# Row maxima issued from GpSimd, value products in two bursts, transposed units reordered

## The diff under test

The DMA of the row maxima is issued by GpSimd's program in place of SyncE's: in the first and last group of a sequence inside `modulate`, in the second between the two splits, in the third behind the scaling of the output weights. The value products are made behind units 1 (key tiles 0 and 1) and 4 (key tiles 2 and 3) in place of all behind unit 3, and wait once for all exponentials of their group. The transposed units follow the order of key tiles 0 0 0 1 0 1 3 2 2 1 3 1 in place of 0 0 0 0 1 1 1 1 2 2 3 3; their widths are 512, 384, 2x256 and 2x128 columns.

```diff
--- before.py
+++ after.py
@@ -58,8 +58,8 @@
 
     PAIR_LISTS = [(h,) for h in range(GH)], [(h, h + 1) for h in range(0, GH, 2)]
     S_UNITS = [(heads, qt) for qt in reversed(range(NT)) for heads in PAIR_LISTS[(qt + 1) * P * 2 <= SEQ]]
-    T_UNITS = [(heads, kt) for kt in range(NT) for heads in PAIR_LISTS[KT_W[kt] * 2 <= SEQ]]
-    T_ENDS = [sum(kt <= last for _, kt in T_UNITS) for last in range(NT)]
+    T_ALL = [[(heads, kt) for heads in PAIR_LISTS[KT_W[kt] * 2 <= SEQ]] for kt in range(NT)]
+    T_UNITS = [T_ALL[kt].pop(0) for kt in (0, 0, 0, 1, 0, 1, 3, 2, 2, 1, 3, 1)]
     NS, NTU = len(S_UNITS), len(T_UNITS)
     S_BANKS, T_BANKS = 4, 2
     assert NS == NTU and NS % S_BANKS == 0 and NTU % T_BANKS == 0
@@ -270,6 +270,7 @@
         s_maxt_mm = sem("maxt_mm")
         s_maxt_out = sem("maxt_out")
         s_max_in = sem("max_in")
+        s_max_seen = sem("max_seen")
         s_t_mm = sem("t_mm")
         s_exp_done = sem("exp_done")
         s_pv_mm = sem("pv_mm")
@@ -443,12 +444,6 @@
                         keep(1 - par, "k", k_parts, k_scr, b + 1)
                     if g == 3 and kind in (FIRST, MID):
                         stack_k(1 - par, b + 1)
-                    if has(kind, g, 1):
-                        m, mg, mpar = n - 1, (g - 1) % GROUPS, par if g else 1 - par
-                        sp.wait_ge(s_maxt_out, m + 1)
-                        sp.dma_start(q_rep[mpar][PROD:ROWS, mg * GH:(mg + 1) * GH, :],
-                                     max_t[:, mg % 2, :])\
-                            .then_inc(s_max_in, 16)
                     if g == 1 and kind in (FIRST, MID):
                         keep(1 - par, "q", q_parts, q_scr, b + 1)
                     if g == 3 and kind != FIRST:
@@ -512,7 +507,7 @@
             pool.iota(pad_no[:, :], pattern=[[P, MAX_TILES]], base=TOP * TOKENS + 1, channel_multiplier=1,
                       allow_small_or_imprecise_dtypes=True).then_inc(s_iota_made, 1)
 
-            def modulate(ln, b, dst, shift):
+            def modulate(ln, b, dst, shift, between=None):
 
                 pool.wait_ge(s_ln_var[ln], b + 1)
                 pool.tensor_tensor(rstd[:, :], var_eps[:, :], neg_half[:, :], ALU.pow).then_inc(s_ln_rstd[ln], 1)
@@ -524,6 +519,8 @@
                 pool.wait_ge(s_ln_normed[ln], b + 1)
                 if ln == "ln1" and isinstance(b, int) and b == 0:
                     pool.wait_ge(s_first_out, 1)
+                if between is not None:
+                    between()
 
                 pool.wait_ge({"ln1": s_ht_mm, "ln2": s_h2t_mm}[ln], met(b))
                 if ln == "ln2":
@@ -571,21 +568,39 @@
                 for g in range(GROUPS):
                     n = b * GROUPS + g
 
+                    def maxima():
+
+                        m, mg, mpar = n - 1, (g - 1) % GROUPS, par if g else 1 - par
+                        apart(pool, m + 1)
+                        pool.wait_ge(s_maxt_out, m + 1)
+                        pool.sem_inc(s_max_seen, 1)
+                        pool.dma_start(q_rep[mpar][PROD:ROWS, mg * GH:(mg + 1) * GH, :],
+                                       max_t[:, mg % 2, :]).then_inc(s_max_in, 16)
+
                     if has(kind, g, 1):
                         split_max(n - 1, (g - 1) % 2)
                     if g == 0 and kind in (FIRST, MID):
                         if isinstance(b, int) and b == 1:
                             pool.wait_ge(s_mod_rest_in, 16)
-                        modulate("ln1", b + 1, h1[:, :, :], SA)
+                        modulate("ln1", b + 1, h1[:, :, :], SA, between=maxima if has(kind, g, 1) else None)
+                    elif g == 0 and has(kind, g, 1):
+                        maxima()
                     if g == 1 and kind in (FIRST, MID):
                         split("q", q_parts, q_rest, b + 1)
+                    if g == 1 and has(kind, g, 1):
+                        maxima()
+                    if g == 1 and kind in (FIRST, MID):
                         split("k", k_parts, k_rest, b + 1)
                     if g == 2 and kind != FIRST:
                         pool.wait_ge(s_att_mm, met(b - 1))
                         pool.tensor_tensor(wo_ga[:, :], wo_sb[:, :], mod_row(b - 1, GA), ALU.mult)\
                             .then_inc(s_woga_made, 1)
+                    if g == 2 and has(kind, g, 1):
+                        maxima()
                     if g == 3 and kind != FIRST:
-                        modulate("ln2", b - 1, h2[:, :, :], SB)
+                        modulate("ln2", b - 1, h2[:, :, :], SB, between=maxima if has(kind, g, 1) else None)
+                    elif g == 3 and has(kind, g, 1):
+                        maxima()
 
             pool.wait_ge(s_mod_near_in, 16)
             pool.wait_ge(s_weights_in, 5 * 16)
@@ -1202,8 +1217,8 @@
 
             def values(n, b, par, g, slot, kt):
 
-                pe.wait_ge(s_exp_done, n * NTU + T_ENDS[kt])
                 if kt == 0:
+                    pe.wait_ge(s_exp_done, (n + 1) * NTU)
                     pe.wait_ge(s_o_out, met(n))
                     if g == 0:
                         pe.wait_ge(s_v_out, b + 1)
@@ -1227,8 +1242,8 @@
                             shifted(n - 2, pt, gt, u)
                         if kind != TAIL:
                             scores(n, b, par, g, u)
-                        if u == 3 and has(kind, g, 3):
-                            for kt in range(NT):
+                        if u in (1, 4) and has(kind, g, 3):
+                            for kt in ((0, 1) if u == 1 else (2, 3)):
                                 values(n - 3, b if g == 3 else b - 1, pp, gp, (g - 3) % 2, kt)
                         if u == 2 and g == 1 and ahead:
                             qk("q", wq_sb, b + 1)
```

## The computation

```python
h = layernorm(x) * (1 + ca) + sa
q = (h @ Wq).reshape(b, t, 16, 8) * 8 ** -0.25
k = (h @ Wk).reshape(b, t, 16, 8) * 8 ** -0.25
v = (h @ Wv).reshape(b, t, 16, 8)
dot = einsum('bqhd,bkhd->bhqk', q, k)
dot = where(causal, dot, -inf)
attn = softmax(dot, axis=-1)
x = x + ga * (einsum('bhqk,bkhd->bqhd', attn, v).reshape(b, t, 128) @ Wo)
h = layernorm(x) * (1 + cb) + sb
x = x + gb * experts(h)
```

## The kernel as it stood

| | |
|---|---|
| Time, median of 3 runs | 690.04 us (684.79 to 692.27) |
| The profiled execution's own time | 689.43 us |
| Its span | 687.4 us |
| TensorE matmul busy (PE) | 581.0 us (85%) |
| TensorE weight load busy (PEld) | 415.8 us (60%) |
| DVE busy | 436.7 us (64%) |
| ScalarE busy (ACT) | 365.5 us (53%) |
| GpSimd busy (POOL) | 262.4 us (38%) |
| Mean granted TensorE clock | 0.915 of full |

### One profiled run, no edit

The page is one execution under the profiler, slowest core; times in us unless marked ns, Lnnn a source line. Parts: engine busy times, 40 slices in busy tenths (PEclk is TensorE's granted clock), DMA queues, the critical chain, the costliest instruction groups (busy, mean ns, idle before and its releaser), DMA issues. The chain is left out here.

```text
span 687.4 us, 16878 instructions
## 1 busy us (share of the span) xinstructions
PE 581.0 (85%) x4924; PEld 415.8 (60%) x4925; DVE 436.7 (64%) x1734; ACT 365.5 (53%) x821; POOL 262.4 (38%) x379
## 2 busy tenths in 40 slices
PE   4369999999979999999999993569999999999910
PEld 1125555555444465555555542469999999999910
DVE  5776978779775787788788765724444444444328
ACT  1025765657654665666666550235555555555533
POOL 5040233324322322323221301047777667767510
PEclk9657999999997997999999997679999999999975
DMA  5576043061340340440610003801111111111267
GB/s 162 164 219 151 16 117 86 27 144 37 88 117 4 78 114 14 99 105 9 149 49 2 17 3 88 293 24 48 46 49 46 46 46 50 46 42 50 42 170 208
DMA packets 38924, 56.11 MB, mean 82 GB/s; under 512 B 7096, under 2 KB 30648, under 8 KB 37728
## 3 DMA queue, kind: packets, MB, share of 16 engines
q1 hardware_dynamic: 30096, 43.95, 24.6%
q0 software_dynamic: 4544, 9.32, 4.6%
q10 hardware_dynamic: 4224, 2.10, 1.0%
HBM read 39.79 MB, written 15.16 MB: 80 GB/s over the span
## 5 line engine op out<-in xcount | busy, mean ns | idle before, releaser
L940 DVE CUSTOM_DVE_ANT_0 masked_s<-s_ps,mask_s 128x256 bf16<-128x256 f32 (+3 forms) x512 | 224.8, 485 | 74.8 <-PE s_ps L1183 66.5
L660 ACT ACTIVATE work<-t_ps 128x512 f32<-128x512 f32 (+2 forms) x384 | 192.5, 530 | 134.7 <-PE t_ps L1199 132.7
L1197 PE MATMUL t_ps<-rep 75*128 75x256 bf16 (+3 forms) x512 | 146.4, 313 | 21.0 <-DMA rep<-max_t 9.0
L1183 PE MATMUL s_ps<-rep 72*128 72x256 bf16 (+3 forms) x512 | 138.6, 317 | 12.5 <-issue 10.0
L1082 DVE TENSOR_TENSOR work<-s_ps,work 128x512 f32<-128x512 f32 x71 | 49.1, 692 | 111.4 <-PE s_ps L1352 111.4
L1199 PE MATMUL t_ps<-mask_t,ident_b 128*128 128x128 bf16 x512 | 105.5, 225 | 0.0
L601 POOL DMA_INDIRECT work<-h_scr,token_i x71 | 71.6, 1008 | 65.3 <-issue 27.8
L1197 PEld LDWEIGHTS t_ps<-rep 75*128 75x128 bf16 x512 | 50.2, 100 | 66.6 <-ACT work L660 35.4
L608 POOL DMA_INDIRECT y_scr<-work,pair_i x71 | 70.1, 987 | 27.8 <-ACT work L721 23.4
L1352 PE MATMUL t_ps<-work,rep 128*128 128x128 f32 x568 | 79.0, 283 | 0.9 <-ACT work L711 0.5
L1211 PE MATMUL pv_ps<-work,v_aug 128*9 128x512 f32 (+3 forms) x1024 | 78.4, 448 | 0.0
(11 more groups left out here) (189 smaller groups left out, 750.4 us busy)
## 6 DMA issues: line engine op xcount, KB each, us to landing
rep<-q_scr SPq DMA_DIRECT2D x21, 384.0 KB
rep<-k_scr SPq DMA_DIRECT2D x7, 1152.0 KB
rep<-in_L_ffn_w SPq DMA_DIRECT2D x2, 2048.0 KB, 11.9
rep<-y_scr SPq DMA_DIRECT2D x16, 256.0 KB, 5.3
q_scr<-split_area SPq DMA_DIRECT2D x24, 128.0 KB, 2.4
k_scr<-split_area SPq DMA_DIRECT2D x24, 128.0 KB, 8.1
mod_rows<-mod_scr SPq DMA_DIRECT2D x1, 2304.0 KB, 8.8
h_scr<-h SPq DMA_DIRECT2D x8, 256.0 KB, 2.3
```

The source lines that it names most:

```text
L660: act.activation(probs[:, slot, heads[0]:heads[-1] + 1, KT_AT[kt]:KT_AT[kt] + KT_W[kt]], t_ps[u % T_BANKS][:, 0, 0:len(heads) * KT_W[kt]] ...
L940: ins = dve.tensor_tensor_reduce(masked_s[:, u % S_BANKS, i * w:(i + 1) * w], s_ps[u % S_BANKS][:, 0, i * w:(i + 1) * w], mask_s[:, SEQ - ...
L1183: ins = pe.matmul(at, q_rep[par][0:PROD, hd, qt * P:(qt + 1) * P], k_rep[par][0:PROD, hd, 0:w], start=True, stop=True)
L1197: pe.matmul(at, k_rep[par][0:ROWS, hd, kt * P:(kt + 1) * P], q_rep[par][0:ROWS, hd, kt * P:SEQ], start=True, stop=True)
```

## Forecast, written ahead of the run

TensorE was taken to set the pace in attention, with only stalls to save. Terms of -13 (bursts and order), -10 (queue) and +7 (late issue) gave -16 us, taken as -13 since stalls partly move: 677 us, range 661 to 692.

## Measured

Run time went up by 4.0%.

| | before | after |
|---|---|---|
| Time, median | 685.79 us (680.23 to 692.27, 6 runs) | 711.65 us (708.53 to 716.9, 6 runs) |
| Ratio, 95% interval | | 1.0397 (1.0354 to 1.0441) |
| Profiled execution, its span | 689.43, 687.4 us | 710.74, 709.0 us |
| PE / DVE / ACT / POOL busy, us | 581.0 / 436.7 / 365.5 / 262.4 | 588.1 / 439.1 / 367.7 / 283.2 |
| Mean granted TensorE clock | 0.915 | 0.906 |

A forecast was written before the change was run, and what follows sets the result against it.

The forecast's parts named there:

- A queue of its own: Row maxima in attention: issued clear of SyncE's copies of q and k, perhaps half of 20.4 us idle returns, 10 us.
- The move costs 7 us: Second group of a batch: issue falls behind the split of q, 1.75 us later plus GpSimd's issue; 7 us likely, 10 worst.
- Shorter bursts of value products and the new order: Attention's transposed products: two bursts and alternating wide and narrow exponentials return a third of 40.0 us TensorE idle, 13 us.
- The strongest way to the other side: All 32 group heads: GpSimd's issue and landing 1 to 2 us longer, TensorE waits, near 705 us; slower had chance 0.13.

## Review

### Why the prediction was wrong

Forecast were 677 us, a gain of 13 us on the 690.04 us of the first three executions; measured was a loss of 25.9 us, from 685.79 to 711.65 us. The main cause is the move of the DMA issue to GpSimd: with SyncE issuing again and all else of the change kept, the kernel took 685.82 us, and with the move alone 718.55 us. In the forecast's sum the move stood at a gain of 3 us (10 for the queue less 7 for the second groups), and it cost 25.8 us (685.82 to 711.65); bursts and order stood at a gain of 13 us, and gave nothing. The lateness shows as TensorE's wait for the row maxima at the head of a group, 32.7 us in place of 9.0 us, and as a lower granted clock behind the longer waits: TensorE was busy for 588.1 us with the products that took 581.0 us before.

- *A queue of its own would give back 10 us.* This step failed in sign. GpSimd's issue begins 0.7 us after the maxima are written (to `max_t`) even when GpSimd stands idle, SyncE's 0.03 us. GpSimd's landing takes 2.2 us in the median, and the last group of a sequence leaves 2.2 us between `max_t` and its next use (2.4 us in the kernel before): SyncE's issue just fits, with waits of 0.2 us at most, and what comes later is waited out. Nor did the queue pass the loads of q and k that SyncE issues before the third group's maxima: the landing there still took 3.1 to 5.1 us, and TensorE waited 5.9 us in all, 4.6 us in the kernel before. Whichever engine issued the maxima, 4.4 to 7.5 us after the first of these loads, the product that waited for them started 9.7 to 12.4 us after it. The Trainium skill ("DMA: Bandwidth & Descriptors", section "Specifications") puts the first byte at about 1 us for a DMA from GpSimd and about 0.6 us for one from SyncE or ScalarE; the direction agrees, and here the difference of 0.65 us lies ahead of the issue row, not behind it.
- *The move costs 7 us, in the second group of a sequence.* Only that group was read. TensorE waited 3.6 us in second groups, but 16.8 us in last groups. The largest lateness was there, where the issue stands behind the second layer norm's product: 1.8 to 2.1 us late and 1.9 to 2.7 us of wait in the middle sequences (3.9 us where the hardware loop turns back, where the kernel before idled 3.7 us for another reason), and the granted clock fell to 0.50 behind it, as after the wait at 266.4 us. With SyncE issuing, but only once GpSimd's program had come to the place of its issue, the kernel took 698.78 us. So about 13.0 us of the loss are GpSimd's program order and about 12.9 us its issuing by itself, each good to about 5 us.
- *Shorter bursts of value products and the new order give back 13 us, a third of 40.0 us of idle time.* With SyncE issuing they gave nothing (ratio 1.0023, 0.9983 to 1.0063). The size was misread: the 40.0 us added idle time of the weight loads, under which products ran on; TensorE's products themselves waited 4.6 us for the exponentials. The mechanism was right in direction: DVE and ScalarE idle less behind a burst, and with SyncE issuing the waits for exponentials and for DVE's residual of q fell from 8.8 to 5.1 us. Part of that came back as a wait for DVE's logits (0.9 to 2.6 us). What was saved, about 0.95 us in each second group and 0.65 us in a sequence (seen with the loads cut), was then given back at the loads of q and k: the third group's maxima were issued 4.4 to 5.9 us after the first load in place of 6.0 to 6.2 us, and TensorE's waits there rose from 4.6 to 8.4 us. With only one head of these loads made the new order took 674.45 us and the old 682.54 us.
- *The strongest way to the other side*, that GpSimd's issue and landing come 1 to 2 us later and TensorE waits at the head of each group, was put at 705 us and comes nearest to what happened: the issue came 0.7 to 2.1 us late, and TensorE waited at 24 of 32 heads. The landing itself showed no delay where no large load was in the way (2.2 us in the median; behind SyncE's issue a waiting product starts after 2.3 to 2.4 us), and the 13 us that were to be eaten were never there. It was held less likely, though the trace had numbers for it: at the end of a last group 2.36 us from SyncE's issue to the next group's first product without a wait, and in another sequence 2.44 us with a wait of 0.16 us, so that hardly any slack was left.

What stays open: whether the long landings from GpSimd's queue would shrink with small loads, and what bursts and order are worth each alone. With GpSimd issuing ahead of its split of q and ahead of the layer norm's product the kernel took 720.74 us. The last group's wait fell to 0.7 to 0.9 us in most sequences, but the third group's rose to 2.1 to 3.5 us. There the delayed split of q brought the loads nearer to the issue of the maxima (5.1 us in place of 7.3), which is the likely cause.

### What to carry to other kernels

Before a small DMA moves to another engine, read the slack from its data being written to their first use, and set against it issue delay, place in the new engine's program and landing; where the old issuer just fits, every delay is waited out: in last groups here an issue 0.03, 1.46 or 2.08 us late gave waits of up to 0.2, about 1.6, and 2.1 to 2.7 us. Read idle time of the product engine alone; a sum with the weight loads can be several times what is to be had (40.0 against 4.6 us here). A stage that gets faster brings its next small transfer nearer to the large ones beside it; look there for the gain that is missing.

### What the hardware showed that was not expected

- A plain DMA of 12 KB took GpSimd 0.65 us of its own time, 32 times (20.7 us), and began 0.68 us after its semaphore although the engine was idle; SyncE began 0.03 us after.
- TensorE was at 1.2 GHz behind waits of 1.8 to 3.9 us at the ends of last groups: at 266.4 us the granted clock was 1.00 up to a wait of 2.38 us and 0.50 from 268.8 to 274.0 us, with TensorE busy for all of it.
- A transfer of 12 KB on a queue of its own did not pass large loads on SyncE's queue: beside them it landed in 3.1 to 5.1 us after the issue, and in 5.2 to 6.5 us when it was issued nearer to them, against 2.2 us in the median.
